# Decoder layer on one core: VectorE's masked maximum moved to the front of each chunk, feed-forward steps moved one to two chunks later

## The edit

In the loop of the stage, VectorE's `masked(n)` now comes before `attn_step` and `ffn_step` of the same chunk (still behind `finish_tile` at c = 0). The feed-forward steps from the transposition of the quantized rows on come later on all engines: that transposition and the gate product move from chunks 3 and 4 to 4 and 5, the steps on the gated and hidden values from 5 to 8 to 6 to 9, the transposition of the quantized hidden values from 9 to 11, the down product from 10 to 12, and the last addition from 11 to 12. VectorE's first three steps (moments, normalization and quantization in chunks 0 to 2) stay. In the tail the matmuls that only keep TensorE busy (`keep_warm`) stay in front of the same transposition.

```diff
 # ScalarE, ffn_step
-                if c == 3:
+                if c == 4:
                     act.wait_ge(s_f4, t + 1)
                     act.activation(xqT[:, :], PS[:, 7, 0:P], ACT.Copy).then_inc(s_f5, 1)
-                if c == 4:
+                if c == 5:
                     act.wait_ge(s_f6, 2 * t + 1)
                     act.activation(fa[:, 0, :], PS[:, 7, 0:FF], ACT.Tanh, scale=0.5).then_inc(s_f7, 1)
-                if c == 9:
+                if c == 11:
                     act.wait_ge(s_f9, t + 1)
...
 # VectorE, ffn_step
-                if c == 5:
+                if c == 6:
                     dve.wait_ge(s_f7, t + 1)
...
-                if c == 6:
+                if c == 7:
                     dve.wait_ge(s_f6, 2 * t + 2)
                     dve.wait_ge(s_fg, t + 1)
...
-                if c == 7:
+                if c == 8:
                     dve.wait_ge(s_fh, t + 1)
                     quantize(fb[:, 2, :], fb[:, 1, :], P, FF // BLOCK, s_f8, (0,))
-                if c == 8:
+                if c == 9:
                     quantize(fb[:, 2, :], fb[:, 1, :], P, FF // BLOCK, s_f8, (1,))
-                if c == 11:
+                if c == 12:
                     dve.wait_ge(s_f11, t + 1)
...
 # VectorE, the loop
                     if c == 0 and t >= 1:
                         finish_tile(t - 1)
+                    n = (t + 1) * NC + LEAD + c
+                    if n < NT * NC:
+                        masked(n)
                     turn, step = attn_turn(t, c)
                     if turn < NT:
                         attn_step(turn, step)
                     if t >= 1:
                         ffn_step(t - 1, c)
-                    n = (t + 1) * NC + LEAD + c
-                    if n < NT * NC:
-                        masked(n)
 # TensorE, ffn_step
-                if c == 3:
+                if c == 4:
                     pe.wait_ge(s_f3, t + 1)
...
-                if c == 4:
+                if c == 5:
                     pe.wait_ge(s_f5, t + 1)
...
-                if c == 6 and t < NT - 1:
+                if c == 7 and t < NT - 1:
                     pe.wait_ge(s_fg, t + 1)
...
-                if c == 9:
+                if c == 11:
                     pe.wait_ge(s_f8, t + 1)
...
-                if c == 10:
+                if c == 12:
                     for j in range(NF):
...
 # TensorE, the tail
-                if c == 9:
+                if c == 11:
                     keep_warm(TAIL_HIDDEN, 0)
```

## What the kernel has to compute

```python
# cross-attention
q = einsum('bqi,oi->bqo', query, W) + b
logits = einsum('bqd,bmd->bqm', q, memories) + (1.0 - mask) * NEG     # (1024, 6404)
out = einsum('bqm,bmd->bqd', softmax(logits), memories)
# feed-forward
xb = x.reshape(..., blocks, 16)                    # fp4_quant_dequant
scale = max(max(|xb|) / 6, 1e-12)
q = GRID[searchsorted(MID, |xb / scale|)] * sign(xb) * scale
gate, y = fp4_linear(x, w_gate), fp4_linear(x, w_up)
x = x + fp4_linear(silu(gate) * y, w_down)
```

## Where the time went without the edit

| what | value |
|---|---|
| median of three runs | 535.52 us |
| the profiled execution: its own time | 537.88 us |
| the profiled execution: span | 536.1 us |
| TensorE (PE) busy | 494.6 us, 92% |
| VectorE (DVE) busy | 361.3 us, 67% |
| ScalarE (ACT) busy | 335.9 us, 63% |
| chain that ended last | PE 71%, DVE 21% |
| masked maximum (L883), one | 667 ns, 85 of them |
| granted TensorE clock, 300 to 520 us | 1.00 of full speed |

### Profiler output for the unedited kernel

One profiled execution on the slowest core, in us unless ns is written; L12 is line 12 of the kernel. 1 busy time (PEld: TensorE's weight loads), 2 busy tenths in 40 slices (PEclk: granted clock), 3 DMA queues, 4 the chain that ended last, 5 costly groups with the idle time before them and its releaser, 6 DMA issues.

```text
span 536.1 us, 9771 instructions
## 1 busy us (share of the span) xinstructions
PE 494.6 (92%) x3480; PEld 320.3 (60%) x3480; DVE 361.3 (67%) x858; ACT 335.9 (63%) x659; POOL 170.6 (32%) x292
## 2 busy tenths in 40 slices
PE   7349899999999999997998999999999999999997
PEld 6205433333333333333545998989889898888896
DVE  6889988887878787742436447766666677664345
ACT  4635777878777777787655573837556373647521
POOL 6820023444453544334353312321322322210000
PEclk9857999999999999999898999999999999999999
DMA  8987300034003300003369633424333533400000
GB/s 238 296 253 144 74 17 3 3 76 105 2 2 90 90 2 3 2 4 117 81 187 330 176 93 109 128 61 153 94 119 94 156 97 84 149 19 1 6 6 6
DMA packets 27956, 49.22 MB, mean 92 GB/s; under 512 B 4140, under 2 KB 15860, under 8 KB 27332
## 3 DMA queue, kind: packets, MB, share of 16 engines
q1 hardware_dynamic: 27156, 47.87, 32.3%
q0 software_dynamic: 224, 0.54, 0.4%
q10 hardware_dynamic: 528, 0.18, 0.1%
HBM read 43.67 MB, written 4.72 MB: 90 GB/s over the span
## 4 chain that ended last, share of the span: by engine, by line
PE 71%; DVE 21%; issue 3%; ACT 2%; DMA 1%; POOL 1%; SPq 1%; DVEq 0%; POOLq 0%; ACTq 0%
PE banks L981 48%; PE banks L1090 12%; PE banks L1246 6%; DVE banks L807 6%; DVE logits L883 2%; PE banks L1101 2%; DVE fa L917 1%; DMA operands<-query_parts 1%; DVE fa L913 1%; DVE qc_lo L854 1%; DVE xn L927 1%; DVE f_small L910 1%; DVE fa L918 1%; PE banks L1153 1%; DVE fa L916 1%
## 5 line engine op out<-in xcount | busy, mean ns | idle before, releaser
L672 ACT ACTIVATE probs<-banks 128x512 f32<-128x512 f32 x288 | 160.2, 599 | 50.7 <-PE banks L981 45.2
L807 DVE CUSTOM_DVE_ANT_0 banks<-banks,decay 128x1024 f32<-128x1024 f32 x128 | 155.0, 1244 | 32.4 <-PE banks L981 31.7
L981 PE MATMUL banks<-operands 112*128 112x512 bf16 (+4 forms) x736 | 149.1, 333 | 21.7 <-DMA operands<-query_parts 14.8
L981 PEld LDWEIGHTS banks<-operands 115*128 115x128 bf16 (+1 forms) x736 | 55.4, 98 | 128.0 <-ACT probs L672 55.5
L981 PEld LDWEIGHTS banks<-mem,pT 128*128 128x128 f32 (+1 forms) x816 | 105.5, 191 | 7.5
L981 PE MATMUL banks<-mem,pT 128*128 128x128 f32 (+1 forms) x816 | 109.1, 275 | 0.0
L693 ACT ACTIVATE pT<-banks 128x512 f32<-128x512 f32 (+1 forms) x104 | 60.4, 580 | 52.0 <-PE banks L1246 52.0
L883 DVE CUSTOM_DVE_ANT_0 logits<-banks,mring 128x512 f32<-128x512 f32 (+1 forms) x85 | 56.5, 667 | 27.4 <-PE banks L981 18.6
L535 POOL TENSOR_SCALAR_AFFINE_SELECT probs<-probs 128x128 f32<-128x128 f32 x128 | 37.1, 293 | 111.0 <-ACT probs L672 109.2
L1090 PE MATMUL banks<-probs,v_ext 128*32 128x512 f32 x512 | 68.7, 609 | 0.1
L527 POOL TENSOR_SCALAR mring<-mring 128x1024 f32<-128x1024 int32 (+1 forms) x46 | 43.8, 952 | 62.0 <-DMA mring<-in_mask_BxSxS_ik 60.0
(11 more groups left out here) (169 smaller groups left out, 502.1 us busy)
## 6 DMA issues: line engine op xcount, KB each, us to landing
mring<-in_mask_BxSxS_ik SPq DMA_DIRECT2D x39, 512.0 KB, 3.7
operands<-key_parts SPq DMA_DIRECT2D x24, 192.0 KB
operands<-query_parts SPq DMA_DIRECT2D x21, 192.0 KB
key_parts<-operand_parts SPq DMA_DIRECT2D x10, 256.0 KB, 3.5
mem<-in_ctx SPq DMA_DIRECT2D x3, 832.0 KB, 9.0
mask<-in_mask_BxSxS_ik SPq DMA_DIRECT2D x9, 256.0 KB, 3.0
pT<-in_mask_BxSxS_ik SPq DMA_DIRECT2D x9, 256.0 KB, 3.0
query_parts<-operand_parts SPq DMA_DIRECT2D x4, 384.0 KB, 5.1
```

The lines of the kernel that those rows point to most:

```text
L672: act.activation(probs[:, to, :], PS[:, u % 3, :], ACT.Exp).then_inc(s_p, 1)
L807: dve.tensor_tensor_reduce(out=rows, in0=rows, in1=decay[:, off:off + S], scale=1.0, scalar=-3.0e38, op0=ALU.mult, op1=ALU.max, accum_out= ...
L981: return pe.matmul(o, a, b, start=start, stop=stop, skip_group_check=alone)
```

## Forecast, written ahead of the run

The prediction took TensorE to bound the stage, waiting only for VectorE. From 535.5 us it took off 7.3 us of waits, giving 528.2, and gave back about 1 us: 529.2 us, 8 times in 10 between 527.6 and 532.0.

## Timing with the edit

Change in run time: -1.0%.

The changed kernel takes 530.36 us (median of four runs, 529.92 to 531.59) beside 535.93 us for the kernel before: a ratio of 0.990 (95% interval 0.9882 to 0.9919), 5.57 us less. The profiled execution of the changed kernel took 529.92 us, with a span of 528.1 us. That of the kernel before lay 2 us above its median, and its trace is 1.75 us later already when the first cross-attention tile is finished, where the change has hardly acted.

A forecast was written before the change was run, and what follows sets the result against it.

The forecast's parts named there:

- The two parts need each other: VectorE's chain to quantized rows: earlier masked maximum adds 0.7 us, later chunk gives 2.1; first part alone 535 to 539.
- The prize: TensorE's three waits for VectorE from 300 to 524 us: 3.1, 2.2 and 2.0 us, 7.3 us in all to win.
- the hidden values get four chunks instead of three: Between up product and hidden values' transposition: room of more than a microsecond against a longest wait of 0.7 us.
- The give-back: About 1 us lost in chunks where VectorE meets GpSimd's mask work or arrives late in a new place.
- The way to the other side: VectorE stops each chunk for logits; feed-forward slips over 1 us per tile and chain, seven tiles: about 538 us; slower 0.03.

## Afterwards

### Why the prediction came out right, and which of its terms were mis-sized

The main cause: TensorE bounds the cross-attention stage, and the change takes away two of the three waits that VectorE imposed on it there, the one for the masked maximum and the one for the quantized rows. Measured where TensorE loads its weights, the waits in the stage fell from 10.4 to 4.8 us. That difference of 5.6 us is about the measured gain (535.93 to 530.36 us, ratio 0.990, 0.9882 to 0.9919); the stage itself is 6.3 us shorter in the two traces.

**The two parts need each other: right for the quantized rows, and stronger than said.** The prediction charged the earlier masked maximum 0.7 us on VectorE's chain to the quantized rows and set the later chunk, 2.1 us, against it. The outcome was as it said, the quantized rows came in time, but the 0.7 us did not show: the chain took 7.3 us in the first tile of the stage with feed-forward steps and 7.5 us before, with one operation fewer beside a conversion of GpSimd. With the masked maximum moved alone the kernel took 542.31 us: no wait for it was left, but TensorE then waited 9.4 us for the quantized rows and 5.9 us for the quantized hidden values. In that first tile the wait of 0.8 us for the masked maximum had in the main moved to the quantized rows, from 0.6 to 1.2 us, with the chain still at 7.3 us. With the later chunks alone it took 551.71 us, with 18.5 us of waits for the masked maximum; 12.0 of them are four waits of 3.0 us, where the masked maximum of chunk 9 stood behind an attention step and half a quantization. So neither half is a gain by itself (+1.1% and +3.0%), and the two together are 1.0% faster. That the later chunks alone would cost that much was not foreseen; the expectation for them was 533 us.

**The prize was mis-sized: 7.3 us by the prediction, 10.4 us by the waits at the weight loads.** The prediction summed the idle time in front of the matmuls. In this profile the ends of matmuls are modelled, and each of these waits is about 0.2 us shorter there than in the rows of the weight loads, which have the three as 4.5, 3.4 and 2.5 us. The changed kernel with GpSimd's mask conversion cut to 128 columns has none of the three left, and its stage takes 187.32 us against 197.77 before, 10.45 us less. It has 0.8 us of waits for ScalarE that the kernel before has not, so by this run the three were worth some 11 us: more than the weight loads say, and far more than 7.3. The Trainium skill, in "Perfetto Trace Analysis", section "Identifying the Most-Contended Engine", says that the busy share of matmuls is no good measure of how near TensorE is to its limit, and points to the busy share of the weight loads and the share of peak arithmetic instead. That is said of busy shares; no run here tests it, and of waits the rows of this case alone speak, with 7.3 us by the matmuls and 10.4 us by the weight loads.

**The step that failed: "the hidden values get four chunks instead of three".** The prediction counted chunks between the up product and the transposition of the hidden values, and held the wait there to be covered. It missed what stands in VectorE's list inside those chunks. The second half of the quantization moved from chunk 8 to chunk 9, behind an attention step that waits for TensorE at the end of chunk 9. That step's variance also releases GpSimd, which waits for it before it takes the inverse root of the variance (0.55 us) and then, at once, converts two pieces of the mask (2.59 us in all). The last two operations of the quantization run beside those conversions and take 1.25 us each instead of 0.53. TensorE waited 0.82 us for them in tile 1, and so in each of four tiles, where it had not waited before; each of these tiles took 30.0 us where 29.0 is possible. Two runs show this. With the second half of the quantization moved back to chunk 8 the kernel took 527.54 us, and three of the four tiles became shorter by just this 1.0 us (the other by 0.7). With the order kept and GpSimd's conversion cut short it took 525.48 us, the operations were back at 0.53 us, and the wait was gone.

**The give-back: right in kind, too small.** The prediction gave back "about 1 us" for VectorE meeting GpSimd's work on the mask or arriving late in a new place. Both happened, and together with 0.8 us of short waits for ScalarE they cost 4.8 us. The two errors of size nearly cancel: 535.5 - 7.3 + 1 = 529.2 us was forecast, and 535.93 - 10.4 + 4.8 = 530.3 us is the same sum with the measured waits (the stage in the traces gained 0.7 us more than they account for). The kernel took 530.36 us, inside the range of 527.6 to 532.0 for a reason that is partly luck.

**The way to the other side** was that VectorE, stopping for logits in every chunk, lets its feed-forward chain slip past the later places. For the hidden values it did slip, by about 1 us in four tiles, but not by those stops: with the stops as they were and GpSimd's conversion cut short, the slip was gone. For the quantized rows it did not: in tile 1 they are ready 0.9 us before TensorE comes. The time given for this way does not follow from its terms: over 1 us in seven tiles for each of two chains, on top of 528.2 us, is over 542 us, not 538.

**Tile by tile.** The last three tiles of the loop gained 4.7 of the 6.3 us by which the stage is shorter in the traces (2.2, 0.6 and 1.9 us); they have no attention step in chunk 9. The first four gained 0.3 to 0.5 us each. In tile 6, 0.6 us was gained although the waits taken away there were 1.5 us: 0.8 us of new waits for ScalarE stand against them, and the chain that ended last runs through ScalarE's exponentials at the end of that tile. No run changes that.

What stays open: the traces of the kernels differ by up to 3.6 us in when the first cross-attention tile is finished (318.5 to 322.1 us), before the feed-forward steps begin. No run isolates why.

### What to carry to other kernels

When steps of several chains are dealt out over the chunks of a loop, count the room of a step not in chunks but by what stands in front of it in its engine's list and what that waits for; moving it one place later can put it behind a wait that ends a whole chunk later. Moving a consumer to the front and giving the delayed chain a later place is one change: here each half alone cost 1.1% and 3.0%. A wait that is taken away can come back at the next one: with the masked maximum moved alone, waits of 0.8 and 0.6 us in one tile became a single one of 1.2 us, and the tile, with a new wait of 0.6 us behind it, was no shorter. To size what a stall of TensorE is worth, read the waits of its weight loads beside those of its matmuls.

### What the runs showed of the hardware

An elementwise VectorE operation on two SBUF tensors (128x352, float32) takes 0.53 us, and 1.24 to 1.25 us when GpSimd converts 128x1024 mask elements in SBUF at the same time. Some operations that read one SBUF tensor were slowed as well: the normalization in the feed-forward (128x128, with two numbers per row) took 1.09 to 1.18 us beside a conversion in the changed kernel and 0.35 us without. The masked maximum, which has one input in PSUM and one in SBUF, was not: it keeps its 0.67 us on average in the kernel before and in the changed one, and takes 0.69 us beside a conversion too. The Trainium skill, in "SBUF — State Buffer", section "Who interferes with whom", says that VectorE's second SBUF input comes through a port shared with GpSimd and that whichever comes second blocks until the other's instruction is done. This trace agrees for the two-input operations that started behind a conversion, with 1.25 us for 0.53.

A stall of TensorE could cost more than its length. With the later chunks alone, TensorE waited 3.0 us in tile 2 and then ran at 0.50 of full speed, its level of 1.2 GHz, for the 4.6 us that were read; a group of three transpositions there was recorded with 0.85 us, where tile 1 of the same kernel has 0.49. The two tiles of that kernel with a lowered clock (0.91 and 0.95 over the tile) took 36.45 and 35.6 us; the other two, with waits of the same length and a clock of 1.00, took 33.8 and 33.9. Why the clock fell in two of the four is not shown.
